# Index tables loaded in rows and transposed on TensorE, scatter indices spilled in SBUF's layout, first node tiles loaded in front

## The diff under test

The source and target tables are loaded as 49 rows of 2 KB (the slot table too), cast to float on VectorE (source and target), transposed on TensorE in four pieces each, and copied from PSUM into the same table as before. The scatter indices are spilled and read back as 128 rows of 784 B. The first four node tiles are loaded from places ahead of their old ones, the first directly behind the source table.

```diff
--- before.py
+++ after.py
@@ -135,7 +135,7 @@
         hs_d = nc.dram_tensor("hs_d", (NS, D), FP32).ap()
         table_d = nc.dram_tensor("table_d", (NC + 1, P), FP32).ap()
         firsts_d = nc.dram_tensor("firsts_d", (1, NC), I32).ap()
-        scat_d = nc.dram_tensor("scat_d", (NT, P, J), I32).ap()
+        scat_d = nc.dram_tensor("scat_d", (P, NC), I32).ap()
         attr_d = nc.dram_tensor("attr_d", (3 * ATTRS, NS), BF16).ap()
         seg_d = nc.dram_tensor("seg_d", (NC, 2 * P), U8).ap()
         lanes_d = nc.dram_tensor("lanes_d", (NC, MASKS * P), FP32).ap()
@@ -350,11 +350,14 @@
 
         def node_load(sp, i, u, on):
 
-            if on(-2):
+            if on(-2) and i + 2 >= 4:
                 t, k = i + 2, (u + 2) % 4
-                if not isinstance(t, int) or t >= 4:
-                    sp.wait_ge(dve_node, step_at(t - 3, Y_STEP))
+                sp.wait_ge(dve_node, step_at(t - 3, Y_STEP))
                 sp.dma_start(xr[:, k], rows_of(x, node_row(t))).then_inc(x_in[k], 16)
+
+        def early_load(sp, t):
+
+            sp.dma_start(xr[:, t], rows_of(x, node_row(t))).then_inc(x_in[t], 16)
 
         def node_store(sp, i, u, on):
             if on(9):
@@ -654,6 +657,8 @@
         masks_ready, cross_in, s_lanes = sem("masks_ready"), sem("cross_in"), sem("s_lanes")
         consts_ready, ord_ready, scat_ready, s_scout = (sem(n) for n in ("consts_ready", "ord_ready", "scat_ready", "s_scout"))
         s_wt = sem("s_wt")
+        raw_ready, raw_T, src_ready, dst_ready, slots_ready = (
+            sem(n) for n in ("raw_ready", "raw_T", "src_ready", "dst_ready", "slots_ready"))
         s_lb, pool_biased = sem("s_lb"), sem("pool_biased")
         s_fin = [sem(f"s_fin{k}") for k in range(2)]
         s_vl = sem("s_vl")
@@ -782,6 +787,9 @@
         bias_rest = rr.rearrange("p a j e -> p (a j e)")[0:SPLIT, 0:NBIAS]
         bq_wide = x1[:, 0].rearrange("p j f -> p (j f)")[:, 0:LAYERS * SPLIT]
 
+        src_raw, src_rows_f = (x1[0:NT, n].rearrange("t j f -> t (j f)") for n in (2, 3))
+        dst_raw, dst_rows_f = (e1T[0:NT, n] for n in range(2))
+        slot_raw = seT[0:NT, 1]
         w1b_rows = x1[0:TERMS, 1, 0, :]
         w1b_rest = x1[0:TERMS, 1, 1, :]
         w1b_part = x1[0:TERMS, 1, 2, :]
@@ -790,6 +798,8 @@
 
         @block.sync
         def _(sp):
+            sp.dma_start(src_raw.bitcast(I32), xsrc_idx.rearrange("t p j -> t (p j)")).then_inc(s_src, 16)
+            early_load(sp, 0)
             for a, b in ((wqT_s, wqT), (wkT_s, wkT)):
                 sp.dma_start(a[:, :, :], b).then_inc(s_w, 16)
             sp.dma_start(bq_s[:, :], bq).then_inc(s_w, 16)
@@ -798,13 +808,14 @@
             sp.dma_start(ws_s[:, :, :], ws).then_inc(s_wn, 16)
             sp.dma_start(w2a_s[:, :], w2a).then_inc(s_wn, 16)
             sp.dma_start(bscol_s[:, :], bs_col).then_inc(s_wn, 16)
-            sp.dma_start(src_all[:, :].rearrange("p (t j) -> p t j", j=J), xsrc_idx.rearrange("t p j -> p t j")).then_inc(s_src, 16)
+            early_load(sp, 1)
             for a, shift in ((dp, 0), (di, 1), (dn, 2)):
                 sp.dma_start(a[:, :, :], chunk_major(shift)).then_inc(s_seg, 16)
 
             def src_step(i, u, on, node):
                 node_load(sp, *node)
                 if i == SRC_FIRST:
+                    early_load(sp, 2)
                     sp.dma_start(bvcol_s[:, :], bv.rearrange("l d -> d l"), allow_slow_non_contiguous=True).then_inc(s_seg, 16)
                     sp.dma_start(attr_raw, wT.rearrange("a (q n) -> (a q) n", q=P // ATTRS)).then_inc(attr_io, 16)
                     sp.dma_start(which[:, :], which_part).then_inc(attr_io, 16)
@@ -815,10 +826,9 @@
                     sp.dma_start(dst_last[:, :], bass.AP(dst_pad.tensor, T, [[0, 1], [T, NT]]),
                                  allow_slow_non_contiguous=True).then_inc(need_in, 16)
                 if i == SRC_FIRST + 1:
-                    sp.dma_start(slot_all[:, :].rearrange("p (t j) -> p t j", j=J),
-                                 slot_ids.rearrange("t p j -> p t j")).then_inc(s_slots, 16)
-                    sp.dma_start(dst_all[:, :].rearrange("p (t j) -> p t j", j=J), xdst_idx.rearrange("t p j -> p t j")
-                                 ).then_inc(s_dst, 16)
+                    early_load(sp, 3)
+                    sp.dma_start(dst_raw.bitcast(I32), xdst_idx.rearrange("t p j -> t (p j)")).then_inc(s_dst, 16)
+                    sp.dma_start(slot_raw, slot_ids.rearrange("t p j -> t (p j)")).then_inc(s_slots, 16)
                     sp.wait_ge(consts_ready, 1)
                     sp.dma_start(table_d[0:1, :], minus[0:1, :]).then_inc(s_table, 16)
                 if i == SRC_FIRST + 2:
@@ -836,8 +846,7 @@
                     sp.dma_start(bass.AP(tail_d.tensor, 0, [[P, HC], [HC * P, 2], [1, P]]), tailb[:, :, :]).then_inc(s_segout, 16)
                 if i == 2:
                     sp.wait_ge(scat_ready, 1)
-                    sp.dma_start(scat_d.rearrange("t p j -> p t j"),
-                                 idx_all[:, :].rearrange("p (t j) -> p t j", j=J)).then_inc(s_scout, 16)
+                    sp.dma_start(scat_d, idx_all[:, :]).then_inc(s_scout, 16)
                 if i == 9 and on(0):
                     sp.wait_ge(masks_ready, 1)
                     for n in range(MASKS):
@@ -924,8 +933,7 @@
                     sp.dma_start(bseg[:, k], seg_rows(t)).then_inc(seg_in[k], 16)
                 if i == 4:
                     sp.wait_ge(soft_dve, 6 * NG * LAYERS)
-                    sp.dma_start(scat_all[:, :].rearrange("p (t j) -> p t j", j=J), scat_d.rearrange("t p j -> p t j")
-                                 ).then_inc(bi_in[0], 16)
+                    sp.dma_start(scat_all[:, :], scat_d).then_inc(bi_in[0], 16)
                 if on(1):
                     t, k = i - 1, (i - 1) % 3
                     if t >= 3:
@@ -1004,7 +1012,7 @@
             gp.memset(zcol[:, :], 0.0).then_inc(s_id, 1)
             gp.memset(er[:, :, :, :], 1.0).then_inc(s_id, 1)
             gp.wait_ge(s_id, 5)
-            gp.wait_ge(s_src, 16)
+            gp.wait_ge(src_ready, 1)
 
             def rows_in(t, j, rows, ids, done):
 
@@ -1064,7 +1072,7 @@
                     rows_in(t, 2, x, src_all, g_in)
             rank_row(NT - 2, 0)
             rank_row(NT - 2, 1)
-            gp.wait_ge(s_dst, 16)
+            gp.wait_ge(dst_ready, 1)
             for t in range(4):
                 held = NT - 1 - (NT - 1 - t) % 4
                 gp.wait_ge(s_e[0], count(0, held))
@@ -1127,7 +1135,16 @@
 
         @block.tensor
         def _(pe):
+            def columns(rows, ps):
+
+                for j in range(J):
+                    mm = nc.tensor.transpose(ps[:, j * NT:(j + 1) * NT], rows.rearrange("t (p j) -> t j p", j=J)[:, j],
+                                             ident[0:NT, 0:NT])
+                mm.then_inc(raw_T, 1)
+
             pe.wait_ge(s_id, 5)
+            pe.wait_ge(raw_ready, 1)
+            columns(src_rows_f, bank[6])
             pe.wait_ge(s_w, 48)
             pe.wait_ge(consts_ready, 2)
 
@@ -1140,7 +1157,12 @@
 
             def src_step(i, u, on, node):
                 if i == SRC_FIRST + 3:
+                    pe.wait_ge(raw_ready, 2)
+                    columns(dst_rows_f, bank[3])
+                    pe.wait_ge(s_slots, 16)
+                    columns(slot_raw, bank[4])
                     pe.wait_ge(ord_ready, 1)
+                    pe.wait_ge(src_ready, 1)
                     for k in range(2):
                         nc.tensor.transpose(bank[6][:, k * HC:(k + 1) * HC], vb[:, k, :], ident[0:HC, 0:HC])
                         mm = nc.tensor.transpose(bank[7][:, k * HC:(k + 1) * HC], vd[:, k, :], ident[0:HC, 0:HC])
@@ -1579,6 +1601,12 @@
                 op.then_inc(s_vl, 1)
                 dve.wait_ge(s_vl, steps[0])
 
+            def table_of(ps):
+
+                return ps[:, 0:NC].rearrange("p (j t) -> p t j", j=J)
+
+            dve.wait_ge(s_src, 16)
+            nc.vector.tensor_copy(src_rows_f, src_raw.bitcast(I32)).then_inc(raw_ready, 1)
             nc.vector.memset(eps_s[:, :], EPS)
             nc.vector.memset(minus[:, :], -1.0).then_inc(consts_ready, 1)
             nc.vector.memset(w1b_s[:, :], 0.0).then_inc(terms_clear, 1)
@@ -1587,6 +1615,8 @@
             link(nc.vector.memset(parts[:, :], 0.0))
             for k in range(0, SPLIT, 32):
                 nc.vector.memset(parts[k:k + 1, :], 1.0)
+            dve.wait_ge(raw_T, 1)
+            nc.vector.tensor_copy(src_all[:, :].rearrange("p (t j) -> p t j", j=J), table_of(bank[6])).then_inc(src_ready, 1)
             dve.wait_ge(s_w, 48)
             dve.wait_ge(consts_ready, 1)
             for l in range(LAYERS):
@@ -1629,6 +1659,18 @@
                 link(nc.vector.scalar_tensor_tensor(vd[:, :, :], notlast, SKIP, di[:, :, :], ALU.mult, ALU.add))
                 nc.vector.tensor_tensor(bsv_s[:, :], bscol_s[:, :], bvcol_s[:, :], ALU.add).then_inc(ord_ready, 1)
 
+            def dst_rows():
+
```

(16 more changed lines are left out.)

## The computation

```python
def gnn(h, w, src, dst, W1, b1, W2):
    tmp = relu(concatenate([h[src], w], axis=1) @ W1.T + b1)
    h_N = segment_sum(tmp, dst, num_segments=100000)
    return relu(concatenate([h, h_N], axis=1) @ W2.T)

def attention(x, src, dst):
    q, k, v, skip = x @ Wq + bq, x @ Wk + bk, x @ Wv + bv, x @ Ws + bs
    logits = sum(q[dst] * k[src], axis=-1) / sqrt(128)
    alpha = segment_softmax(logits, dst)
    return segment_sum(alpha[:, None] * v[src], dst) + skip

x = layernorm(x + gnn(x, edge_attr_3, src, dst, W1, b1, W2))
h = x
for l in range(3):
    h = attention(h, src, dst)      # weights of layer l; relu after the first two
x = layernorm(x + h)
```

## Baseline

| | before |
|---|---|
| time, median of 3 | 2315.88 us (2313.34 to 2318.01) |
| the profiled execution: its time, its span | 2315.11 us, 2313.3 us |
| busy TensorE matmul, weight load | 2071.7 us, 1645.7 us |
| busy VectorE, ScalarE, GpSimd | 2027.9 us, 1684.5 us, 1379.7 us |
| DMA packets, of these under 512 B | 563730, 82501 |
| 60 to 80 us: TensorE busy, granted clock | 11.14 us, 0.83 |
| 300 to 400 us: TensorE busy, granted clock | 100.00 us, 1.00 |

### One profiled run, no edit

How to read it: one execution, slowest core, us unless ns; L and a number is a source line. 1 busy time by engine, 2 the same in 40 slices (tenths; PEclk the granted TensorE clock), 3 DMA queues, 4 the chain that set the end, 5 groups by cost and what they waited for, 6 DMA issues and landing times. The chain is left out here.

```text
span 2313.3 us, 52402 instructions
## 1 busy us (share of the span) xinstructions
PE 2071.7 (90%) x14246; PEld 1645.7 (71%) x14246; DVE 2027.9 (88%) x9892; ACT 1684.5 (73%) x3960; POOL 1379.7 (60%) x1415
## 2 busy tenths in 40 slices
PE   4899999999999999898989989989998988899881
PEld 4688888887878787676766667665676666777771
DVE  6899998989999999998888798877899988999993
ACT  2688888888888888866656766557776767788882
POOL 3677777741777777256773276771465652255576
PEclk8999999999999999999999999999999999999996
DMA  7887777765666666356977567886555555555561
GB/s 117 139 230 218 210 221 211 222 202 157 179 186 191 188 189 175 120 163 176 256 228 219 163 178 212 244 234 194 150 176 158 162 149 158 143 179 179 170 205 61
DMA packets 563730, 422.72 MB, mean 183 GB/s; under 512 B 82501, under 2 KB 490609, under 8 KB 563440
## 3 DMA queue, kind: packets, MB, share of 16 engines
q1 hardware_dynamic: 519103, 330.32, 49.9%
q0 software_dynamic: 43904, 88.44, 14.7%
q10 hardware_dynamic: 432, 0.60, 0.1%
HBM read 225.97 MB, written 194.74 MB: 182 GB/s over the span
## 5 line engine op out<-in xcount | busy, mean ns | idle before, releaser
L1011 POOL DMA_INDIRECT er<-u,slot_rows x588 | 567.9, 966 | 429.0 <-issue 302.6
L483 ACT ACTIVATE ob<-zb,fbias,ri 128x128 f32<-128x128 f32 x784 | 320.9, 484 | 2.8 <-DMA out_rows<-ob 2.8
L1120 POOL DMA_INDIRECT out_rows<-hT,logit_c x196 | 195.2, 996 | 174.4 <-issue 172.0
L1024 POOL DMA_INDIRECT found_rows<-table_d,chunk_i x196 | 185.4, 946 | 153.8 <-DVE chunk_i L1652 59.0
L1011 POOL DMA_INDIRECT er<-in_x,src_all x196 | 190.0, 969 | 102.6 <-issue 45.0
L577 DVE TENSOR_SCALAR x<-yb,mv,ri 128x128 f32<-128x128 f32 x784 | 236.3, 369 | 0.0
L763 DVE SCALAR_TENSOR_TENSOR g1T<-bseg,g1T,bank 128x128 f32<-128x128 uint8 x567 | 196.1, 346 | 43.2 <-PE bank L1368 19.9
L1011 POOL DMA_INDIRECT er<-in_x,dst_all x196 | 195.0, 995 | 63.8 <-issue 46.6
L449 ACT ACTIVATE xT<-bank 128x512 f32<-128x512 f32 x196 | 116.5, 595 | 144.5 <-PE bank L381 144.4
L397 PEld LDWEIGHTS bank<-ws_s,h2T 128*128 128x128 f32 x1568 | 206.2, 194 | 7.3
L410 PE MATMUL bank<-w2a_s,xT 128*128 128x128 f32 x1568 | 210.8, 278 | 0.3 <-DVE ri L558 0.3
(11 more groups left out here) (252 smaller groups left out, 5564.3 us busy)
## 6 DMA issues: line engine op xcount, KB each, us to landing
xr<-in_x SPq DMA_DIRECT2D x196, 256.0 KB
u<-e SPq DMA_DIRECT2D x196, 256.0 KB
out_rows<-ob SPq DMA_DIRECT2D x196, 256.0 KB
hs_d<-er SPq DMA_DIRECT2D x147, 256.0 KB
u<-r SPq DMA_DIRECT2D x98, 256.0 KB, 4.0
hr<-hs_d SPq DMA_DIRECT2D x98, 256.0 KB
bseg<-seg_d SPq DMA_DIRECT2D x147, 128.0 KB
msg_d<-mrow SPq DMA_DIRECT2D x49, 256.0 KB
```

Source lines behind the costliest of these rows:

```text
L483: op = nc.scalar.activation(ob[:, k, j, :], zb[:, u % 4, j, :], ACT.Identity, scale=ri[:, u % 4, 0, j:j + 1], bias=fbias[:, u % 4, j:j + 1])
L1011: gp.indirect_dma_start(er[:, t % 4, j, 0:D], None, rows, bass.IndirectOffsetOnAxis(ids[:, t * J + j:t * J + j + 1], 0)).then_inc(done[t % ...
L1024: gp.indirect_dma_start(found_rows[:, k, j, :], None, table_d, bass.IndirectOffsetOnAxis(chunk_i[:, PAIR * r + j:PAIR * r + j + 1], 0)).th ...
L1120: gp.indirect_dma_start(out, bass.IndirectOffsetOnAxis(scat_all[:, t * J + j:t * J + j + 1], 0), hT[:, t * T + j * P:t * T + (j + 1) * P], ...
```

## On the chip

Run time stayed within half a per cent, down by 0.38%.

The kernel now takes 2304.49 us (median of 11 runs, 2300.48 to 2310.12) against 2313.34 us (11 runs, 2309.79 to 2318.01): 8.85 us less, a ratio of 0.9962 with a 95% interval of 0.9951 to 0.9972. The profiled execution took 2310.12 us, the longest of the eleven, so its early stages are read here for where the time went, and its end is not read as a total.

The account below looks back on a forecast made before the run. The prediction took the kernel to be bound by TensorE in its first stage from about 100 us on. Gains of 8 + 2 + 1 + 1 = 12 us gave 2304 us, range 2294 to 2313.

Parts of the forecast that it names:

- The hole, 8 us of idle time and 2 us of low clock, 10 us in all: TensorE's 8.86 us idle before the edge-term matmul at 77.52 us: 8 us won, plus 2 us from low clock after it.
- How the spill makes the hole: SyncE's index store at 59.65 us, in 16-byte pieces, makes the edge-term loads behind it take 9.20 us to issue.
- A gain of 1 us in the set-up: Ahead of 48 us: tables without 16-byte pieces and earlier gathers, against added VectorE work and a load wait; 1 us gained.
- The wait of 4.29 us for the chunk index: VectorE's wait in the set-up, ahead of 48 us, which should go.
- the two casts and three copies: Work added to VectorE, which runs the set-up in order; some 2 to 3 us in all.
- 1 us at the reload: Last layer: the index reload delays the next loads, VectorE waits 2.46 us; half of it, 1 us, may show.
- That a gain made ahead of 100 us stays: From about 100 us TensorE bounds the first stage, so time won before that stays and time lost isn't won back.
- the sum of 12 us: Whole kernel: 8 us idle time, 2 us clock, 1 us set-up and 1 us reload, giving 2304 us.

## Afterwards

### Why the total came out right, and which steps did not

The main cause: the spill of the scatter indices went out in 6,272 pieces of 16 bytes, took 16.5 us to land, and held up the transfers that TensorE needed next; in the new layout, 128 pieces of 784 B, it lands in 2.9 us, and the hole of 8.86 us in TensorE's work is gone. With the spill and its reload changed alone the kernel took 2300.63 us against 2315.38; with everything but these changed it took 2316.95. The rest of the change brings no gain that can be measured.

- **The hole, 8 us of idle time and 2 us of low clock, 10 us in all.** Right, in both parts. The stretch around it, from ScalarE's eighth to its eleventh copy of a node tile, shortened from 42.34 to 32.51 us, 9.83 us: TensorE's idle time in it fell by 7.58 us (8.86 to 1.28) and its busy time by 2.25 us, with a granted clock of 0.88 before and 1.00 after.
- **How the spill makes the hole.** The prediction read it as loads that SyncE couldn't issue, 9.20 us long. That is what held the matmuls at that place, but only part of the cause. With the same pieces issued from ScalarE's queue the loads were issued in 2.37 us and the matmuls on them didn't wait, yet TensorE stood idle for 8.22 us right behind, waiting for a gather that GpSimd had issued, and the time was 2310.60 against 2313.28 us (ratio 0.9990, 0.9977 to 1.0004). It is the DMA engines that are taken up, not the one queue: in ten microseconds soon after the spill was issued, with eight indirect loads issued in each, GpSimd's queue moved 73 packets in the kernel before and 224 in the changed one.
- **A gain of 1 us in the set-up.** This is the step that failed. The wait of 4.29 us for the chunk index went, as forecast, and the two casts and three copies took 1.96 us, where 2 to 3 had been counted. What was not sized were the waits: in the profile VectorE's second node tile came 5.07 us later (37.46 against 32.39 us). The parts: the first bias input lands 1.55 us later (VectorE takes it up at 6.67 instead of 5.12 us), as a table and a node tile now go ahead of it; the cast of the target table waits 2.77 us for its load and takes 0.34 us with its gap; two copies more stand ahead of the second tile. The result is that the first transposes of edge rows start at 49.79 us instead of 49.11. Nor is that a firm loss: the unchanged set-up started them at 49.11, 47.57 and 46.60 us in three executions, the changed one at 49.79 and 47.97. The gain wasn't there; a loss of about a microsecond (means of 48.88 and 47.76) lies inside this spread.
- **1 us at the reload.** The right thing, and more than forecast. The reload lands after 2.8 instead of 6.5 us, ScalarE's wait behind it is 2.66 instead of 3.87 us and VectorE's 2.46 us are gone. Eight node tiles around it (from ScalarE's 177th copy to its 185th) took 91.71, 90.80 and 91.25 us in the three profiles with a reload in pieces of 16 bytes (the kernel before, the changed one with spill and reload put back, the one that issues the spill from ScalarE), and 88.60, 88.52 and 89.06 us in the three with rows (the changed kernel, the one with spill and reload changed alone, the changed one with the target table's cast later): means of 91.25 and 88.73, 2.5 us apart. Each is one execution, but the two groups don't touch. No run changed the reload alone, so its share of the time itself is not measured.
- **That a gain made ahead of 100 us stays.** Right as far as it can be seen. The lead of the changed kernel over the one before was 8.81 us at the eleventh node tile, at about 106 us, and 8.4 to 9.0 us up to 1391 us. Later single executions drift by some microseconds either way, so a pair of profiles can't show it to the end.

So the sum of 12 us was about 3 us above the 8.85 measured (6.5 to 11.3 by the interval). The two halves of the change, run apart, say where. By its ratio (0.9946, 0.9925 to 0.9966) the spill with its reload is worth 12.5 us (7.9 to 17.4), against 11 forecast. The rest by its ratio (1.0012, 0.9999 to 1.0024) costs 2.8 us (from 0.2 gained to 5.6 lost), against 1 us of gain forecast: the gain in the set-up is the term that was too high, and whether the rest costs time is not shown. That 2304 us was met so closely is in part luck, as the three runs that it was counted from had a median of 2315.88 us, 2.5 above that of the eleven.

### What to carry to other kernels

Count the pieces of a small transfer, not its bytes: 98 KB in pieces of 16 bytes cost this kernel 9.8 us, because it ran among loads that the busiest engine needed, while taking three such loads out of the set-up brought no gain that could be measured, as VectorE got work and waits for it. A scratch table that only the kernel itself reads back has no need of a layout in DRAM other than SBUF's own. And when a stalled queue shows beside a hole, ask whether the queue or the DMA engines behind it are full: issuing the same pieces from another engine won 2.11 of the 9.83 us here.

### What the runs showed that was not expected

The same 98 KB in the same 6,272 pieces were much slower out than in. The tile view of the spilled table gives the time from issue to landing; with one store and one load in each kernel, the smallest is the load and the largest the store. First the kernel before, then the changed kernel, then the one with the pieces issued by ScalarE:

```profile
DMA to landing us min/median/max: 6.5/11.5/16.5
```

```profile
DMA to landing us min/median/max: 2.8/2.9/2.9
```

```profile
DMA to landing us min/median/max: 7.1/12.0/16.8
```

Spread evenly over 16 DMA engines, 6,272 pieces are 392 for each, so an estimate from these rows is 42 ns for a piece stored to DRAM (16.5 us / 392) and 17 ns for one loaded (6.5 us / 392). The loads of the tables, which landed after 6.7 us (source) and 8.6 us (slot) in the kernel before, were like the reload and not like the spill; with the spill alone changed, the slot and target tables, issued 0.5 us apart, both had landed 12.5 us after the first was issued, about 16 ns a piece by the same count. Little else competed with the spill: from 62 to 72 us all transfers together moved 0.27 MB. But no run changed the direction alone. The Trainium skill's page "DMA: Bandwidth & Descriptors" ("Specifications") says that below 512 B the DMA engines read, modify and write; stores that cost more than loads are in line with that, but no run here shows the reads.

The set-up of one and the same program also varies more than the rest of the first stage: 2.51 us between the earliest and the latest of three executions (46.60 to 49.11 us), where from the eleventh node tile on the leads between kernels stay within 0.4 us up to 500 us. Late in the run the executions drift more: from the 157th to the 177th copy of a node tile, near 1.8 ms and away from everything that was changed, there passed 158.0 to 163.6 us in the six profiles, at granted clocks of 0.97 to 0.93. The total of a single execution therefore tells little of a gain of 9 us.
